# New rows made and scattered in the expert stage, routing in two halves, and 13 unread products between the layers

## What was changed

`s` (halved) and `x` are stored to one DRAM array `sx`, a row of 256 per token. In the expert stage GpSimd gathers the `sx` rows of the tile's tokens, three tiles ahead, multiplies the gate by s and adds x; VectorE takes bn_stats and bn_aggr of the new row; GpSimd scatters rows of 130 numbers (x, mean, variance) in place of 128. The reload brings x and the statistics together. VectorE now does the normalisation, into a buffer of its own for each block. Logits go to two banks and routing is done in two halves, the second within layer 1's first block. Thirteen products into bank 4, which nobody reads, stand on TensorE between the expert stage and the first transpose.

```diff
+    RX = P + 2
+    sx = nc.dram_tensor("sx", [ntok, 2 * P], fp).ap()
-    gs = nc.dram_tensor("gs", [ntok, P], fp).ap()
+    gs = nc.dram_tensor("gs", [ntok, RX], fp).ap()
 ...
-        GROUPS = ((0, 1), (1, 3), (3, 5), (5, 8))
+        GROUPS = ((0, 1), (1, 2), (2, 4), (4, 6), (6, 8))
 ...  # SyncE
+            sp.dma_start(sx[:, P:2 * P], x).then_inc(sx_in, 16)
+            def store_s(n):
+                sp.wait_ge(a_bo.sem, a_bo.at(n, 1))
+                sp.dma_start(sx_v[:, n * TB:(n + 1) * TB, 0:P], s_all[:, n * TB:(n + 1) * TB, :]).then_inc(sx_in, 16)
 ...
-                sp.dma_start(g_all[:, c * CH:(c + 1) * CH, :], g_v[:, c * CH:(c + 1) * CH, :]).then_inc(g_in[c], 16)
+                sp.dma_start(xrow[:, c * CH:(c + 1) * CH, :], g_v[:, c * CH:(c + 1) * CH, :]).then_inc(g_in[c], 16)
 ...  # GpSimd, expert stage
-            def scatter_g(k, u):
+            def gather_sx(k, u, loads):
+                pool.wait_ge(e_ld[u], loads * 16)
+                pool.sem_inc(pool_turn, 1)
+                nc.gpsimd.indirect_dma_start(sxg[u], None, sx, bass.IndirectOffsetOnAxis(xsb[u][:, P:RW].bitcast(i32), 0),
+                                             bounds_check=ntok - 1, oob_is_err=False).then_inc(e_gx[u], 16)
+            def new_rows(k, u, loads):
                 pool.wait_ge(e_g.sem, e_g.at(k, 1))
+                pool.wait_ge(e_gx[u], loads * 16)
+                nc.gpsimd.tensor_tensor(gout[u], gout[u], sxg[u][:, 0:P], ALU.mult).then_inc(e_gs.sem, 1)
+                pool.wait_ge(e_gs.sem, e_gs.at(k, 1))
+                nc.gpsimd.tensor_tensor(row[u][:, 0:P], gout[u], sxg[u][:, P:2 * P], ALU.add).then_inc(e_x.sem, 1)
+            def scatter_rows(k, u):
+                pool.wait_ge(e_st.sem, e_st.at(k, 1))
                 pool.sem_inc(pool_turn, 1)
-                nc.gpsimd.indirect_dma_start(gs, bass.IndirectOffsetOnAxis(xsb[u][:, P:RW].bitcast(i32), 0), gout[u], None,
+                nc.gpsimd.indirect_dma_start(gs, bass.IndirectOffsetOnAxis(xsb[u][:, P:RW].bitcast(i32), 0), row[u], None,
                                              bounds_check=ntok - 1, oob_is_err=False).then_inc(e_sc[u], 16)
+            AHEAD = 3
+            def tile0(k, u, loads, first=False, left=AHEAD):
+                new_rows(k, u, loads)
+                if not first:
+                    scatter_rows(k - 1, (u - 1) % NU)
+                if left >= AHEAD:
+                    gather_sx(k + AHEAD, (u + AHEAD) % NU, loads + (u + AHEAD) // NU)
 ...  # VectorE, expert stage
+            def stats1(k, u):
+                dve.wait_ge(e_x.sem, e_x.at(k, 1))
+                v.bn_stats(st1[u % 2], row[u][:, 0:P]).then_inc(e_bn.sem, 1)
+                dve.wait_ge(e_bn.sem, e_bn.at(k, 1))
+                dve.sem_inc(st_turn, 1)
+                v.bn_aggr(row[u][:, P:RX], st1[u % 2]).then_inc(e_st.sem, 1)
 ...  # at the end of VectorE's tile0(k)
                     silu0(k - 1, (u - 1) % NU)
+                if not first and not second:
+                    stats1(k - 2, (u - 2) % NU)
 ...  # VectorE, between the layers
-            def residual0(c):
-                link(v.scalar_tensor_tensor(s_all[:, c_, :], s_all[:, c_, :], 0.5, g_all[:, c_, :], ALU.mult, ALU.mult))
-                link(v.tensor_tensor(x_all[:, c_, :], x_all[:, c_, :], s_all[:, c_, :], ALU.add))
-                stats(c)
+            def normalise1(i):
+                for j in range(TB):
+                    t = i * TB + j
+                    r = v.tensor_scalar(xn1[i][:, j, :], x_all[:, t, :], xrow[:, t, P:P + 1], rstd_all[:, t:t + 1], ALU.subtract, ALU.mult)
+                r.then_inc(b_xn.sem, 1)
 ...
-            route()
+            route(0)
             layer1(0, 0, before=0)      # has route(1) behind the maxima of its first tile
 ...  # TensorE, between the layers
+            for n in range(13):
+                mm(banks[4][:, :], ident[:, :], w4_sb[:, :, :].rearrange("p n d -> p (n d)"), start=True, stop=True)
             next_T(0)
             next_T(1)
             for n in range(NB):
                 gate1(n)
                 if n + 2 < NB:
                     next_T(n + 2)
-            qkv1(0, 0, 0, True, loads=1)
+                if n == HALF + 1:
+                    qkv1(0, 0, 0, True, loads=1)
```

More of the change, by code:

```diff
@@ L105, in signal @@
             return Signal(sem(name), per, start)
-        x_all = sb("x_all", [P, NTILE, P])
+        xrow = sb("xrow", [P, NTILE, RX])
+        x_all = xrow[:, :, 0:P]
         s_all = sb("s_all", [P, NTILE, P])
@@ L126, in two_layers @@
         w2x = wts[:, (E + 1) * WB:(E + 1) * (WB + FF)].rearrange("p (e c d) -> p e c d", e=E + 1, c=FC)
-        g_all = wts[:, 0:ntok].rearrange("p (n d) -> p n d", d=P)
         l_sb = [sb(f"l{n}_sb", [P, E, P]) for n in (1, 2, 3)]
@@ L195, in two_layers @@
         gout = [part(P) for _ in range(NU)]
+        sxg = [part(2 * P) for _ in range(NU)]
+        row = [part(RX) for _ in range(NU)]
+        st1 = [part(6) for _ in range(2)]
         xsT = [part(P) for _ in range(2)]
@@ L216, in two_layers @@
         cw = lay(part(NTILE * E), "p (n e) -> p n e", e=E)
[L217 to L224, removed]
+        hbp = part(P)
+        NR = NTILE // 2
+        gate_bufs = wts[:, 10 * NT:]
+        gw = [lay(gate_bufs[:, n * NR * E:(n + 1) * NR * E], "p (n e) -> p n e", e=E) for n in range(6)]
+        p01 = lay(gate_bufs[:, 6 * NR * E:6 * NR * E + 2 * NR], "p (n e) -> p n e", e=2)
+        sm = [gate_bufs[:, 6 * NR * E + (n + 2) * NR:6 * NR * E + (n + 3) * NR] for n in range(4)]
+        xn_at = [wts[:, n * NT:(n + 1) * NT] for n in (*range(10), *range(14, 18))] + [o1, oT1]
+        xn1 = [lay(a, "p (j d) -> p j d", j=TB) for a in xn_at]
         xT_all = s_all.rearrange("p n d -> p (n d)")
@@ L232, in two_layers @@
         av3 = wts[:, 6 * NT:6 * NT + H * H * HD]
+        logits = [banks[b][:, 0:NR * E] for b in (3, 6)]
         mx = [banks[7][:, n * H:(n + 1) * H] for n in range(2)]
@@ L237, in two_layers @@
         CH = NTILE // NX
-        GROUPS = ((0, 1), (1, 3), (3, 5), (5, 8))
+        HALF = NB // 2
+        GROUPS = ((0, 1), (1, 2), (2, 4), (4, 6), (6, 8))
         x_in = [sem(f"x_in{c}") for c in range(NX)]
@@ L253, in two_layers @@
         var_ready, sd_ready = sem("var_ready"), sem("sd_ready")
-        var2_ready, sd2_ready = sem("var2_ready"), sem("sd2_ready")
-        norm_ready = sem("norm_ready")
+        sd2_ready = sem("sd2_ready")
+        sx_in, st_turn = sem("sx_in"), sem("st_turn")
         onehot_ready, counts_done = sem("onehot_ready"), sem("counts_done")
@@ L291, in two_layers @@
         e_g = signal("e_g")
+        e_gx = [sem(f"e_gx{u}") for u in range(NU)]
+        e_gs = signal("e_gs")
+        e_x = signal("e_x")
+        e_bn = signal("e_bn")
+        e_st = signal("e_st")
         b_xn = signal("b_xn")
@@ L356, in two_layers @@
         g_v = gs.rearrange("(n p) d -> p n d", p=P)
+        sx_v = sx.rearrange("(n p) d -> p n d", p=P)
         xs_v = xs.rearrange("(k p) r -> k p r", p=P)
@@ L384, in _ @@
                 sp.dma_start(l_sb[n][:, :, :], lw.rearrange("e d f -> d e f")).then_inc(wb_in, 16)
+            sp.dma_start(sx[:, P:2 * P], x).then_inc(sx_in, 16)
+            def store_s(n):
+                sp.wait_ge(a_bo.sem, a_bo.at(n, 1))
+                sp.dma_start(sx_v[:, n * TB:(n + 1) * TB, 0:P], s_all[:, n * TB:(n + 1) * TB, :]).then_inc(sx_in, 16)
+            for n in range(NB - 2):
+                store_s(n)
             for p in range(2):
@@ L391, in _ @@
                 sp.dma_start(xsb[u], xs_v[u]).then_inc(e_ld[u], 16)
+            for n in range(NB - 2, NB):
+                store_s(n)
             with sp.Fori(1, NI - 1) as i:
@@ L429, in _ @@
             store(0)
+            sp.wait_ge(b_cw, 2)
             with sp.Fori(1, (NB - 2) // 2) as r:
@@ L474, in _ @@
                 add_bias(n)
-            def scatter_g(k, u):
-                pool.wait_ge(e_g.sem, e_g.at(k, 1))
+            def gather_sx(k, u, loads):
[4 more added lines that the diff above has]
+            def new_rows(k, u, loads):
+                pool.wait_ge(e_g.sem, e_g.at(k, 1))
+                pool.wait_ge(e_gx[u], loads * 16)
[4 more added lines that the diff above has]
+                pool.wait_ge(e_st.sem, e_st.at(k, 1))
                 pool.sem_inc(pool_turn, 1)
-                nc.gpsimd.indirect_dma_start(gs, bass.IndirectOffsetOnAxis(xsb[u][:, P:RW].bitcast(i32), 0), gout[u], None,
+                nc.gpsimd.indirect_dma_start(gs, bass.IndirectOffsetOnAxis(xsb[u][:, P:RW].bitcast(i32), 0), row[u], None,
                                              bounds_check=ntok - 1, oob_is_err=False).then_inc(e_sc[u], 16)
-            with pool.Fori(0, NI - 1) as i:
+            AHEAD = 3
[5 more added lines that the diff above has]
+                    gather_sx(k + AHEAD, (u + AHEAD) % NU, loads + (u + AHEAD) // NU)
+            pool.wait_ge(sx_in, 16 * (NB + 1))
+            for u in range(AHEAD):
+                gather_sx(u, u, 1)
```

(89 more changed lines are left out.)

## The program it belongs to

```python
x = L0_attn_x                          # (32, 256, 128)
xn = _layernorm(x, axis=-1)
s = _L0_attn_ref(xn, ...)              # recurrent mixing along the sequence
g = _silu(_L0_ffn_ref(xn, ...))        # two experts per token, picked by a sum of two channels
x = x + s * g
xn = _layernorm(x, axis=-1)
s = _L1_attn_ref(xn, ...)              # attention between the 16 heads of one token
g = _silu(_L1_ffn_ref(xn, ...))        # gate softmax, top 2 of 8, three-layer experts
x = x + s * g
```

## Where the time went without the edit

| What | us |
|---|---|
| median of three runs | 1058.82 (1057.61 to 1061.88) |
| profiled execution: its time / its span | 1057.58 / 1055.8 |
| PE, DVE, ACT, POOL busy in the span | 950.1, 867.5, 648.6, 616.0 |
| 200 to 470 us (expert stage from 211): PE, DVE, ACT, POOL busy | 262.57, 168.49, 110.87, 67.96 |
| 480 to 540 us: PE, DVE, ACT, POOL busy | 36.29, 38.90, 33.95, 0.00 |
| 600 to 1056 us (layer 1): PE, DVE, ACT, POOL busy | 440.76, 444.27, 356.35, 426.76 |

### One profiled run, no edit

One profiled execution on the slowest core, in us unless ns is written; L12 is line 12 of the kernel. 1 busy time (PEld: TensorE's weight loads), 2 busy tenths in 40 slices (PEclk: granted clock), 3 DMA queues, 4 the chain that ended last, 5 costly groups with the idle time before them and its releaser, 6 DMA issues.

```text
span 1055.8 us, 20309 instructions
## 1 busy us (share of the span) xinstructions
PE 950.1 (90%) x5675; PEld 726.6 (69%) x5676; DVE 867.5 (82%) x1412; ACT 648.6 (61%) x1655; POOL 616.0 (58%) x396
## 2 busy tenths in 40 slices
PE   0769999799999999991798999999999999999994
PEld 0335555499999999991775667666766666666663
DVE  6857989656666666666839999999999999999996
ACT  1346777444334444342765888887787788877874
POOL 0075566112222222220005899999999999999997
PEclk9879999999999999995557999999999999999997
DMA  9960000011111111116000000000000000000001
GB/s 262 219 206 25 28 30 30 4 31 38 36 36 36 33 33 33 33 30 170 11 1 2 11 12 22 20 20 20 20 16 5 20 20 20 20 20 20 10 1 30
DMA packets 61072, 43.21 MB, mean 41 GB/s; under 512 B 7128, under 2 KB 54498, under 8 KB 61040
## 3 DMA queue, kind: packets, MB, share of 16 engines
q1 hardware_dynamic: 56720, 34.38, 13.1%
q0 software_dynamic: 4320, 8.43, 2.5%
HBM read 20.97 MB, written 17.83 MB: 37 GB/s over the span
## 4 chain that ended last, share of the span: by engine, by line
PE 40%; DVE 35%; issue 16%; SPq 3%; DMA 3%; POOL 2%; ACT 1%; DVEq 1%; POOLq 0%; ACTq 0%
PE bank L1279 12%; PE bank L1290 12%; DVE work L1042 10%; DVE work L1046 9%; PE bank L1209 5%; PE bank L1319 4%; DVE bank L1050 2%; DMA xs<-work 2%; SPq L375 2%; PE bank L1233 2%; PE bank L1234 1%; DVE work L1077 1%; DVE st_all L788 1%; DVE work L907 1%; PE bank L1350 1%
## 5 line engine op out<-in xcount | busy, mean ns | idle before, releaser
L1319 PE MATMUL bank<-work,l_sb 128*128 128x512 f32 x512 | 247.3, 606 | 0.3
L501 POOL TENSOR_TENSOR work<-work 128x2048 f32<-128x2048 f32 x49 | 184.3, 3762 | 98.1 <-ACT work L691 98.1
L479 POOL DMA_INDIRECT gs<-work x71 | 69.1, 974 | 198.3 <-DVE work L967 180.0
L1209 PEld LDWEIGHTS bank<-l_sb,wts 128*128 128x128 f32 x1024 | 134.2, 194 | 58.3 <-issue 42.0
L509 POOL TENSOR_TENSOR work<-work 128x512 f32<-128x512 f32 x128 | 163.2, 1275 | 9.8 <-ACT work L667 7.2
L667 ACT ACTIVATE work<-bank,work 128x128 f32<-128x128 f32 x512 | 146.1, 371 | 28.9 <-PE bank L1209 28.2
L1042 DVE TENSOR_TENSOR work<-bank,work 128x2048 f32<-128x2048 f32 x64 | 146.2, 2284 | 0.6
L1046 DVE TENSOR_REDUCE work<-work 128x256 f32<-128x2048 f32 x64 | 145.2, 2269 | 0.1
L1319 PEld LDWEIGHTS bank<-work,l_sb 128*128 128x128 f32 x512 | 90.5, 193 | 77.3 <-issue 57.7
L1209 PE MATMUL bank<-l_sb,wts 128*128 128x128 f32 x1024 | 136.9, 277 | 3.0 <-ACT work L667 3.0
L1279 PE MATMUL bank<-work 128*128 128x128 f32 x1136 | 139.6, 277 | 0.0
(11 more groups left out here) (176 smaller groups left out, 1506.6 us busy)
## 6 DMA issues: line engine op xcount, KB each, us to landing
xs<-work SPq DMA_DIRECT2D x8, 580.5 KB, 12.8
work<-xs SPq DMA_DIRECT2D x71, 64.5 KB, 1.8
x_all<-in_x SPq DMA_DIRECT2D x8, 512.0 KB, 7.2
wts<-gs SPq DMA_DIRECT2D x8, 512.0 KB, 7.5
work<-s_all SPq DMA_DIRECT2D x16, 256.0 KB, 2.4
out<-wts SPq DMA_DIRECT2D x16, 256.0 KB, 2.3
wts<-in_w1b SPq DMA_DIRECT2D x1, 2322.0 KB, 17.6
l_sb<-in_l SPq DMA_DIRECT2D x3, 512.0 KB
```

Source lines behind the costliest of these rows:

```text
L501: nc.gpsimd.tensor_tensor(a[:, :, 0:HD, :].rearrange("p h d g -> p h g d"), a_b, v_b, ALU.mult).then_inc(b_av.sem, 1)
L1209: last = mm(dst[:, j * P:(j + 1) * P], src[:, j * P:(j + 1) * P], rhs, start=True, stop=True)
L1319: mm(banks[4 + k % 2][:, :], l_sb[n - 1][:, e, :], xT[p] if n == 1 else h1s[e % 2], start=True, stop=True).then_inc(b_h.sem, 1)
```

## Forecast, written ahead of the run

The prediction took TensorE, 97% busy at 3.68 us a tile, to fill the expert stage, and serial work to bound the gap between the layers. Its sum was 1059 - 40 + 15 = 1034 us, range 1016 to 1056.

## On the chip

Change in run time: +1.4%.

| | us |
|---|---|
| before, median of four runs | 1058.21 (1057.38 to 1061.88) |
| after, median of four runs | 1074.80 (1071.43 to 1075.75) |
| ratio | 1.0144, 95% interval 1.0111 to 1.0178 |
| after, profiled execution: its time / its span | 1071.43 / 1069.5 |

The change made the kernel 1.4% slower: 16.6 us between the medians, clear of the interval. The forecast was 1034 us.

The account below looks back on a forecast made before the run.

Parts of the forecast that it names:

- GpSimd's round of a tile: Expert stage: two indirect transfers of 1.27 us each and two products of about 0.35 take 3.3 to 3.7 us with waits.
- the ring of row buffers: Expert stage: the scatter that frees a row buffer comes a tile later, so the six are nearly used up.
- the higher clock: Between the layers: TensorE is kept at it by the 13 products and follows the loads.
- The second half of the routing: Inside layer 1, which VectorE limits: it costs 7 us again, leaving a net gain of 40 us.
- The expert stage: A tile goes from 3.68 to 3.9 us, 0.2 x 71 = 15 us more.
- the third suspect: Expert stage: VectorE gains about 0.6 us of work per tile, where it had gaps of 0.6 us.
- 40 us less forecast: Net gain outside the expert stage: 47 us less between the layers, 7 us back for the second half of routing.
- Between the layers: Reload ends near 500 us, half a routing near 509, against 556.6 before: 47 us less.
- Its normalisations: Between the layers, VectorE: 0.21 us each, 13 us for 64, mostly under the reload.
- The tail behind the last expert product: Before the reload: two GpSimd and two VectorE operations now follow the last product, some 2 us.
- one rival: Expert stage: a 4.3 us tile costs 43 us more, time 1062; no chance of its own, slower overall got 0.08.
- three rounds within 0.4 us of the limit: Expert stage: GpSimd, VectorE and the ring were all called close to the 3.68 us tile.

## Review

### Why the prediction was wrong

The forecast was a kernel 24 us faster, 1034 us; it became 17 us slower. The sum named what would act, but three of its steps failed. GpSimd's round of a tile was put at 3.3 to 3.7 us and took about 4.0, and the ring of row buffers was called nearly used up and priced at nothing. TensorE was to keep the higher clock and follow the loads, and it did neither to the end. The second half of the routing was given no wait and no slowing beside GpSimd. The kernel is slower because the expert stage grew by 30 us: GpSimd's round of four operations is longer than the tile was, and the row buffers come free too late. With both cured, by a plain load in place of GpSimd's gather and eight buffers in place of six, the stage was back at 263.8 us (262.4 before the change) and the kernel took 1039.9 us, all else of the change kept.

**The expert stage: 15 us forecast, 30 measured. This is the main cause.** The forecast put GpSimd's new round at 3.3 to 3.7 us and took 3.9 us for a tile; the tile became 292.3 / 71 = 4.12 us. GpSimd's round has the gather at 1.19 us (median) and 0.31 before it, the scatter at 1.06 and 0.40 before it, and two products of 0.46 with 0.08 between: together about 4.0 us. Of the terms, the products had been put at 0.35, with no row named for it, and each transfer at 1.27 with its gap, where they take 1.50 and 1.46. With a ring of eight buffers, in which nothing else stood in the way, GpSimd's round of 3.90 us was the tile, and the stage 284.3 us.

**The ring of six row buffers was named, but not priced.** A buffer is loaded again when its scatter has landed. The scatter now waits for the statistics and stands behind the next tile's two products. In one round of each trace it starts 8.4 us behind the tile's last expert product (371.0 and 379.42 us), where it had started 3.6 us behind it (341.0 and 344.61): more than one tile later. Two timelines show the room that was lost. Before the change, a reload stood ready for its transpose (L1271) a tile and more ahead:

```profile
343.34 3.88 SPq L395 DMA_DIRECT2D work<-xs  x2
```

This reload was issued at 343.34 us, and the transpose that waits for it ran at 349.88: 6.5 us. After the change the reload that was issued at 377.84 us serves the transpose at 380.53, 2.7 us later, and the weight loads behind it stand 0.47 us for "issue":

```profile
377.84 4.47 SPq L420 DMA_DIRECT2D work<-xs  x2
...
379.42 1.06 POOL L521 DMA_INDIRECT gs<-work  x1 [0.40 <-issue]
...
380.53 0.15 PEld L1322 LDWEIGHTS bank<-ident,work 128*128 128x128 f32 x1
...
381.15 0.97 PEld L1341 LDWEIGHTS bank<-wts,work 128*128 128x128 f32 x8 [0.47 <-issue]
```

The next reload (issued at 381.96, transpose at 384.71) was just in time: no stop behind it. A reload lands some 1.8 us after its issue (median before the change; the profile of after has no figure). TensorE's sequencer stands at the wait for the reload, and only behind it can it fetch the number of the tile's expert (TENSOR_LOAD, 0.30 us) and work out addresses, which before it had done under the 16 products of the tile before. The rows of the sequencer show it, the kernel before first, then after (`--source` of the fetch's line in short windows: shortest, median, longest in ns, first and last start):

```profile
L1284 PEldq TENSOR_LOAD <-tcls x2: 299/300/301, 340.9 to 344.5; - x2
```

```profile
L1335 PEldq TENSOR_LOAD <-tcls x1: 297/297/297, 380.3 to 380.3; - x1
```

```profile
L1335 PEldq TENSOR_LOAD <-tcls x1: 313/313/313, 384.1 to 384.1; - x1
```

Before the change the fetch at 344.5 us ran 1.7 us ahead of the transpose (346.19). After it, the fetch ran 0.2 us ahead of the transpose at 380.53, which has a stop behind it, and 0.6 us ahead of the one at 384.71, which has none. The weight loads waited 21.4 us for "issue" with six buffers and 1.6 us with eight, where a fetch ran 1.6 us ahead again (344.8 and 346.4 us).

**Neither cause showed its price alone.** With the gather replaced by a plain load the kernel took 1060.0 us, with eight buffers 1066.3 us, and with both 1039.9 us, against 1074.8. The expert stage was 281.0, 284.3 and 263.8 us, against 292.3, and 262.4 before the change. With six buffers the plain load wins 11 us of stage, with eight 20 us. VectorE's added statistics, the third suspect, cost nothing in the last of these kernels, which had them. With six buffers, taking them out alone gave a stage of 286.9 us and 1071.1 us, likely since the scatter then did not wait for them; taking them and the gather out still left 279.8 us. In the kernel before the change, the scatter put off by one tile and nothing else gave 1063.1 us, 0.5% more: the delay alone costs little. What makes 17 us of it in the kernel with neither gather nor statistics is most likely the two products that stand ahead of each scatter there; no run took those away, nor the traffic of the plain load.

**The half routing inside layer 1: 7 us forecast, 22 between the two attention products.** The forecast took the operations' own time. They take 8 us. VectorE also stood 5.2 us for logits, as it had come there before TensorE finished the gate products; it stood 3.2 us for the exponential, which on ScalarE stands behind work that waits for TensorE; and three products of 0.42 us took 6.6 us while GpSimd ran its own. 8.1 + 5.2 + 3.2 + (6.6 - 1.3) = 21.8. This is where the time stood, and not what the split cost. With both halves run before layer 1, VectorE waited for the same logits there, 10.8 us, and from the last expert product to the second attention product it was 68.0 us, against 67.8 with the split and 87.0 before the change. The kernel took 1068.9 us, 6 less. In its profiled execution the clock fell earlier and the last logits came 3 us later than in the changed kernel's, counted from the last expert product; an estimate of what the split cost is therefore 3 us, and the other 3 are not placed. So the step from the last expert product to the second attention product is the one to compare: 40 us less forecast, 19.2 measured.

The first of the three slow products ended 0.3 us after GpSimd's 128x2048 product, which had started 0.2 us before it. The Trainium skill, page "SBUF — State Buffer", section "SBUF: two separate sides", says that VectorE with two inputs in SBUF and a GpSimd instruction that reads SBUF contend for a shared port pair, which is an exclusive lock: whoever starts first has it for the whole instruction, and the other blocks. The trace agrees: 3.85 us beside GpSimd's 3.75, 0.42 when GpSimd did nothing.

**Between the layers: 47 us less forecast, 41 measured.** Residual and statistics left the path as forecast. Up to the first attention product it was VectorE that set the pace:

```profile
535.97 1.71 PE L1404 MATMUL bank<-gate_sb,s_all 128*128 128x8 f32 x8
...
537.04 2.14 DVE L1070 TENSOR_SCALAR work<-xrow,rstd_all 128x128 f32<-128x128 f32 x8
...
539.08 0.42 DVE L1156 TENSOR_TENSOR wts<-bank,rows_sb 128x256 f32<-128x256 f32 x1
```

The first half's logits were complete at 537.7 us, and VectorE came to the routing at 539.1. Its normalisations took 2.14/8 = 0.27 us each, where 0.21 had been forecast, and the half routing 8.1 us, where it was 7. TensorE's clock told in the second half. The granted clock was 1.00 under the 13 unread products (506.7 to 518.0 us), TensorE then did nothing until 520.3, then transposes and gate logits, and the clock fell to 0.50, 1.2 GHz, between 526 and 527. From there each block of transposes and gate logits took 2.45 us, where it took 1.28 at the higher level; the last logits came at 558 us, and these are the 5.2 us that VectorE waited for inside layer 1. As an estimate from these rows, the last 11 blocks at the higher level would have been 11 x (2.45 - 1.28) = 13 us shorter, and the last logits there near 545 us. No run kept the clock up. Without the 13 products the kernel took 1073.1 us, the same. The tail behind the last expert product also grew, from 4.5 to 7.9 us up to the first reload (475.0 to 479.5, and 506.6 to 514.5), where 2 more had been forecast: GpSimd still had tiles in its queue.

**The sum.** Forecast -47 + 7 + 15 = -25. Measured -41.0 + 21.8 + 29.9, with 1.7 from a later start of the stage and 1.4 in the rest of layer 1, both within what executions differ by: +13.8. The miss lies in equal parts in the stage (15 us more than forecast) and in the second half of the routing (15 more), and 6 more between the layers. The forecast named one rival, GpSimd or the ring setting a tile of 4.3 us, with a time of 1062. It had the cause right, and both together. Its tile was too long (4.12 measured) and its time too short, since it kept the 40 us between the layers. The forecast gave 0.14 to all that was not faster, when three rounds within 0.4 us of the limit called for much more.

What stays open is what a clock that stays up would be worth, and how much of the gather's 1.19 us is VectorE's copy of the expert weights in its way. With eight buffers the gather's median is 1.01 us, and GpSimd's two products are longer instead, 0.55 and 0.68 us on average against 0.46. No run took the copy away.

### What to carry to other kernels

When work moves into a stage that one engine fills, add up each engine's whole round there, the gaps ahead of its instructions included, from rows of the same kind of instruction; an engine that had been 75% idle became the limit with four short operations. Then follow each buffer of a ring once around: the time from the instruction that frees it to the one that needs it again is a second limit, and it can hide behind the first, so that curing either alone shows a fraction of its worth. Work that is put off to fill a later hole has to find its inputs ready there, and no product of GpSimd beside it that slows it. And when two kernels are compared by traces, cut them at the same instructions up to the point where the paths meet again: a wait that moves from one side of a cut to the other is no gain and no loss.

### What the runs showed of the hardware

- Three VectorE products of 128x256 between SBUF tiles took 3.85, 1.38 and 1.37 us beside GpSimd's products, and 0.42 us each when GpSimd did nothing.
- A late reload can cost TensorE time that the profile does not put down to the transfer, since its sequencer's fetch (0.30 us) and address work come behind the wait: with neither gather nor statistics the weight loads stood 25 times, 13.5 us in all, for "issue", and 2.2 us for reloads; with six buffers in the changed kernel 21.4 us for "issue", with eight 1.6.
- GpSimd's indirect transfer took 0.97 us in the kernel before and 1.06 (scatter, median) and 1.19 us (gather, median) in the changed one, with 0.3 to 0.4 us ahead of each.
- In the changed kernel the clock fell between 526 and 527 us, while TensorE did transposes and gate products of eight columns (9.02 us busy of the 10 from 520 to 530); the last of 13 products of 512 columns had ended at 518.0 at full clock. In other executions it fell up to 6 us earlier, counted from the last expert product. Without the 13 products it was 0.50 from the first transpose on, and in the kernel before it stayed at 0.50 from 480 to 540 us through the same work.
